# Probabilities of two of four groups transposed in 32x32 blocks by VectorE and regrouped by transfers, in a graph transformer layer

## The chip, the cores and the metric

One Trainium2 chip, 8 cores, each running the same program on its own eighth of the batch; nothing passes between cores. The metric is device time in microseconds (us) of the slowest core, the median of several executions. Engines are called PE (TensorE), DVE (VectorE), ACT (ScalarE), POOL (GpSimd) and SP (SyncE, which here only issues transfers).

## The reference

64 graphs of 128 nodes with 384 features in float32, an adjacency bias per graph (128x128, shared by the 8 heads), one transformer layer with post-normalisation, and at the end a layer norm over input plus output:

```
q, k, v = x @ wq + bq, x @ wk + bk, x @ wv + bv          # 8 heads of 48
attn    = softmax(q k^T / sqrt(48) + adj)                # over the 128 keys
x1      = rmsnorm(x + (attn v) @ wo + bo) * alpha1 + gamma1
y       = rmsnorm(x1 + silu(x1 @ w1 + b1) @ w2 + b2) * alpha2 + gamma2   # 1536 hidden
out     = layernorm(x + y)
```

## The kernel before

A core has 8 graphs, worked in 4 groups (numbered 0 to 3; the change speaks of them as 1 to 4) of two graphs, called tiles 0 and 1 (`TILES` = 2). One group is 256 tokens. Dense products are made from a high and a low part of each operand (hi·hi, hi·lo, lo·hi: three fp32r matmuls per step, `product`, L470 to L481, whose matmuls all stand under L474), so weights and activations are split into `_hi` and `_lo` by ACT, DVE and POOL. The attention matmuls (scores L571, context L594) and the transposes (L581, L617) are plain fp32.

Each engine's program is a list of steps written out by hand: `SYNC_ORDER`, `TENSOR_ORDER`, `SCALAR_ORDER`, `VECTOR_ORDER` and `GPSIMD_ORDER` (L33 to L92). An entry such as `up.0:0-3@3,2,1,6` is the step `up` of group 0, numbers 0 to 3, with the PSUM banks that it takes. An engine does its steps strictly in that order and waits on semaphores inside each; before PE takes a bank it waits until the tile that lay there has been read (`free_bank`, L497). Steps of neighbouring groups are interleaved, so that the attention of group 2 runs among the feed-forward matmuls of group 0, and that of group 3 among those of groups 0 to 2.

Attention of one tile goes as follows. `scores` (L556) makes 8 products of 128x128 in two banks. `add_adj` (L833) adds the bias and writes `probs` [128 queries, 8 heads, 128 keys] in two halves of 4 heads; `maximum` (L849), `exponentials` (L691, one ACT instruction per head) and `normalize_probs` (L863) work on `probs` in place. `transpose_probs` (L574) makes 8 PE transposes into two banks; `evacuate_probsT` copies them to `probsT` [128 keys, 8 heads, 128 queries], heads 0 to 3 by ACT (L700) and 4 to 7 by DVE (L854). `context_step` (L585) multiplies with v. There is one `probs` and one `probsT`: the next tile's `add_adj` waits until the transposes have read `probs` (L841, L843), and the next evacuation waits for the context product. SP's `move_heads` (L394) and `move_context` (L406) are small transfers inside SBUF that regroup heads of 48 rows.

In the feed-forward part `up` (12 steps of 9 matmuls over 256 columns) is followed by ACT's `silu_parts` (L735: a half and a tanh), DVE's `hidden` (L903) and `hidden_high` (L910), and `hidden_low` on POOL (L1035) or DVE (L916). `half_z` and `hT` are rings of 3: the silu part f waits for the low part of f-3 (L739 to L742). `down` has 12 steps of 6 matmuls over 384 columns, which wait for the low parts (L644).

The host hands the kernel x twice, once transposed (`xT_in`, for q, k and v) and once as rows (`x_in`, for the residuals).

Of the kernel before, what the change touches and what calls it, by code (L numbers as in the profile page):

```python
# [10 lines left out]
AX_X = mybir.AxisListType.X  # L11

CORES = 8
# [40 lines left out]
    qk.2:0-2 w_hi.0:3 probsT.0:1 w_hi.0:5 exp.1:0-3 qk.2:3-4 ctxT_hi.0:1 probsT.1:0 w_hi.0:8 exp.1:4-7 qk.2:5
    squares1.0:0-1 qk.3:0-1 ctxT_hi.1:0 w_hi.0:6 qk.3:2-4 probsT.1:1 qk.3:5 x1T_hi.0:0-1 silu.0:0-2 exp.2:0-1
    silu.0:3-4 ctxT_hi.1:1 exp.2:2-3 silu.0:5-6 squares1.1:0 probsT.2:0 silu.0:7-9 exp.2:4-7 squares1.1:1 ctxT_hi.2:0
    silu.0:10-11 exp.3:0-3 x1T_hi.1:0-1 squares2.0:0-1 silu.1:0-1 probsT.2:1 silu.1:2-5 ctxT_hi.2:1 silu.1:6-8
    probsT.3:0 silu.1:9-11 squares1.2:0 exp.3:4 ctxT_hi.3:0 squares1.2:1 exp.3:5-7 x1T_hi.2:0-1 squares2.1:0-1
# [5 lines left out]
    add_adj.0:2-3 max.0:2-3 w_lo.0:4 norm.0:2-3 ctxT_lo.0:0 w_lo.0:2 probsT.0:1 add_adj.1:0-1 max.1:0-1 w_lo.0:3
    norm.1:0-1 v.1:0 ctxT_lo.0:1 w_hi.0:7 v.1:1 probsT.1:0 add_adj.1:2-3 max.1:2-3 residual1.0:0 xT_split.3:0 norm.1:2
    residual1.0:1 norm.1:3 w_lo.0:5 ctxT_lo.1:0 x1_scaled.0:0-1 x1.0:0 w_lo.0:6 x1.0:1 probsT.1:1 w_lo.0:8
    x1T_lo.0:0-1 add_adj.2:0 max.2:0 add_adj.2:1 hidden.0:0 max.2:1 hidden_hi.0:0 hidden.0:1 v.2:0 hidden_hi.0:1 v.2:1
    hidden.0:2-3 hidden_hi.0:2-3 residual1.1:0 norm.2:0-1 ctxT_lo.1:1 hidden.0:4 hidden_hi.0:4 hidden.0:5-6
    hidden_hi.0:5-6 add_adj.2:2-3 max.2:2-3 hidden.0:7 probsT.2:0 hidden.0:8-9 x1_scaled.1:0 hidden_hi.0:7-8
    residual1.1:1 norm.2:2-3 ctxT_lo.2:0 hidden.0:10 x1_scaled.1:1 hidden_hi.0:9 hidden_lo.0:8 hidden_hi.0:10  # L70
    hidden_lo.0:9 hidden.0:11 hidden_lo.0:10 hidden_hi.0:11 add_adj.3:0 max.3:0 add_adj.3:1 max.3:1 probsT.2:1
    x1.1:0-1 x1T_lo.1:0-1 y2.0:0 norm.3:0 z.0:0 y2.0:1 norm.3:1 z.0:1 hidden.1:0 out.0:0 hidden.1:1-2 hidden_hi.1:0-2
    v.3:0 probsT.3:0 add_adj.3:2 hidden.1:3 out.0:1 hidden_hi.1:3 hidden.1:4-5 hidden_hi.1:4 max.3:2 hidden_hi.1:5
    hidden.1:6-7 hidden_hi.1:6 v.3:1 hidden_hi.1:7 ctxT_lo.2:1 add_adj.3:3 max.3:3 hidden.1:8-10 hidden_hi.1:8-10
    hidden_lo.1:8-9 hidden.1:11 residual1.2:0 hidden_lo.1:10 hidden_hi.1:11 residual1.2:1 y2.1:0 x1_scaled.2:0-1
    ctxT_lo.3:0 x1.2:0-1 norm.3:2-3 x1T_lo.2:0-1 y2.1:1 z.1:0 hidden.2:0-1 z.1:1 hidden_hi.2:0 probsT.3:1
    hidden_hi.2:1 hidden.2:2-3 hidden_hi.2:2-3 hidden.2:4 hidden_hi.2:4 ctxT_lo.3:1 hidden.2:5 residual1.3:0
    hidden.2:6 hidden_hi.2:5-6 out.1:0 hidden.2:7-8 hidden_hi.2:7-8 residual1.3:1 hidden_lo.2:8 x1_scaled.3:0
    hidden.2:9-10 x1_scaled.3:1 out.1:1 hidden_hi.2:9 hidden.2:11 hidden_hi.2:10-11 hidden_lo.2:9-10 x1.3:0-1 y2.2:0
    x1T_lo.3:0-1 hidden.3:0-1 hidden_hi.3:0-1 y2.2:1 hidden.3:2 hidden_hi.3:2 hidden.3:3 hidden_hi.3:3 hidden.3:4  # L80
    hidden_hi.3:4 hidden.3:5-6 hidden_hi.3:5-6 z.2:0 hidden.3:7-8 hidden_hi.3:7 z.2:1 hidden_hi.3:8 hidden.3:9
    hidden_lo.3:8 hidden_hi.3:9 hidden.3:10 hidden_lo.3:9 hidden_hi.3:10 hidden.3:11 hidden_hi.3:11 hidden_lo.3:10
    out.2:0-1 y2.3:0 last.3:1 z.3:0 y2.3:1 z.3:1 out.3:0-1
# [22 lines left out]
def build(nc, xT_d, x_d, adj_d, watt_d, w1_d, w2_d, cols_d, rows_d, ident_d, out_d):  # L106
# [25 lines left out]
    with ExitStack() as ctx:  # L132
# [229 lines left out]
        def _(sp):  # L362
# [92 lines left out]
            for k in range(KD):  # L455
# [3 lines left out]
                "x1": load_x1, "x_gamma2": load_x_gamma2, "heads": move_heads, "ctx": move_context, "out": store,  # L459
# [7 lines left out]
        def _(pe):  # L467
# [117 lines left out]
            def context_step(g, t):  # L585

                pe.wait_ge(pt_evacuated0.sem, pt_evacuated0.at(g, t + 1))
                pe.wait_ge(pt_evacuated1.sem, pt_evacuated1.at(g, t + 1))
                if t == 0:
                    pe.wait_ge(v_evacuated.sem, v_evacuated.at(g, TILES))  # L590
                free_bank("context", g, t)
                for h in range(HEADS):
                    c, odd = divmod(h, 2)
                    done = nc.tensor.matmul(  # L594
                        bank("context", g, t)[64 * odd : 64 * (odd + 1), tokens(c)],
                        v[:, t, h, :], probsT[:, odd * HALF + c, :], start=True, stop=True,
                    )
# [73 lines left out]
        def _(act):  # L671
# [5 lines left out]
            def evacuate_qk(g, n):  # L677
# [454 lines left out]
```

## Time and profile before

| | us |
|---|---|
| median of 3 runs | 199.68 (199.65 to 200.12) |
| the profiled execution: its own time | 199.85 |
| its span, first to last instruction, slowest core (core 4) | 198.0 |
| spans of the 8 cores | 195.3 to 198.0 |
| PE busy | 186.3 |
| ACT busy | 109.6 |

The profiled execution's time is 1.85 us more than its span; that part lies outside all instructions. A view by line gives for each group of instructions how many there are and the mean duration of one. PE's matmuls overlap, so durations of PE don't add up: for PE the chain of work that ended last, in order of time, says how long a run of matmuls occupied the engine.

### The profile page before, as it was taken

How to read it: one execution, taken by the hardware profiler on the slowest of the kernel's cores; microseconds unless marked ns; L12 is line 12 of the kernel's file. 1: busy time of each engine (PE TensorE's matmuls, PEld its weight loads, DVE VectorE, ACT ScalarE, POOL GpSimd, SP SyncE). 2: the span in 40 equal slices, each digit the busy share in tenths (PEclk: the TensorE clock that was granted, in tenths of full speed). 3: DMA queues.
4: the chain of work that ended last, by engine and by line, in shares of the span. 5: the costliest groups of instructions: out<-in, count | busy, mean ns of one | idle time of the engine just before them, and what ended most of it. 6: DMA issues, size and time to landing. Idle time of an engine off the chain costs nothing.

```text
span 198.0 us, 3965 instructions; the slowest of 8 cores (195.3 to 198.0 us)
## 1 busy us (share of the span) xinstructions
PE 186.3 (94%) x1450; PEld 180.5 (91%) x1450; DVE 147.9 (75%) x320; ACT 109.6 (55%) x319; POOL 75.6 (38%) x84
## 2 busy tenths in 40 slices
PE   7699989999999999999999999999999999999960
PEld 6689979999999999999999999999999899999950
DVE  1283599899999779979685987489787652799454
ACT  3263588984964698945454564827377014863110
POOL 2000012305343374215257480614983520674651
PEclk9999999999999999999999999999999999999997
DMA  5966995476840202400001230000201400002202
GB/s 109 244 194 179 225 297 168 110 239 193 302 135 1 79 3 38 129 23 1 0 2 45 69 140 12 0 20 3 81 20 40 122 3 0 3 0 79 79 0 79
DMA packets 9843, 17.17 MB, mean 87 GB/s; under 512 B 1248, under 2 KB 7648, under 8 KB 9824
## 3 DMA queue, kind: packets, MB, share of 16 engines
q1 hardware_dynamic: 9824, 16.92, 29.4%
q8 instruction: 11, 0.18, 0.4%
q14 instruction: 8, 0.07, 0.1%
HBM read 13.77 MB, written 1.57 MB: 77 GB/s over the span
## 4 chain that ended last, share of the span: by engine, by line
PE 81%; DMA 7%; DVE 3%; ACT 2%; SPq 2%; POOL 2%; issue 1%; POOLq 0%; ACTq 0%
PE psum L474 67%; PE psum L594 4%; DMA stage<-watt_in 4%; PE psum L581 3%; PE psum L571 3%; DMA xT<-xT_in 3%; PE psum L523 2%; PE psum L617 1%; ACT qkT L689 1%; POOL hT_lo L1037 1%; SPq L401 1%; DVE probs L868 1%; DVE xT_lo L798 0%; DVE y L970 0%; ACT w_hi L675 0%
## 5 line engine op out<-in xcount | busy, mean ns | idle before, releaser
L1037 POOL TENSOR_TENSOR hT_lo<-hT,hT_hi 128x256 fp32r<-128x256 f32 x36 | 29.8, 837 | 43.1 <-DVE hT_hi L914 43.1
L474 PE MATMUL psum<-x1T_hi,w_hi 128*128 128x256 f32 x162 | 45.9, 284 | 0.0
L474 PE MATMUL psum<-x1T_lo,w_hi 128*128 128x256 f32 x162 | 45.3, 280 | 0.0
L474 PE MATMUL psum<-x1T_hi,w_lo 128*128 128x256 f32 x162 | 45.3, 280 | 0.0
L743 ACT ACTIVATE half_z<-psum,cols_scaled 128x256 f32<-128x256 f32 x48 | 22.5, 469 | 24.7 <-PE psum L474 11.7
L906 DVE SCALAR_TENSOR_TENSOR hT<-hT,half_z 128x256 f32<-128x256 f32 x48 | 24.5, 523 | 11.7 <-ACT hT L747 11.2
L474 PE MATMUL psum<-w_hi,hT_hi 128*128 128x384 f32 x96 | 32.8, 342 | 0.4 <-POOL hT_lo L1037 0.4
L474 PE MATMUL psum<-w_hi,hT_lo 128*128 128x384 f32 x96 | 32.3, 337 | 0.0
L474 PE MATMUL psum<-w_lo,hT_hi 128*128 128x384 f32 x96 | 32.3, 337 | 0.0
L474 PEld LDWEIGHTS psum<-x1T_hi,w_hi 128*128 128x128 f32 x162 | 30.4, 188 | 0.5 <-issue 0.3
L474 PEld LDWEIGHTS psum<-x1T_hi,w_lo 128*128 128x128 f32 x162 | 30.5, 188 | 0.0
L474 PEld LDWEIGHTS psum<-x1T_lo,w_hi 128*128 128x128 f32 x162 | 30.4, 188 | 0.0
L695 ACT ACTIVATE probs<-probs,neg_max 128x128 f32<-128x128 f32 x64 | 24.8, 389 | 5.2 <-DVE neg_max L852 5.2
L747 ACT ACTIVATE hT<-half_z 128x256 f32<-128x256 f32 x48 | 20.1, 418 | 1.5
L1047 POOL TENSOR_TENSOR rstd<-mean_square,minus_half 128x1 f32<-128x1 f32 x16 | 11.8, 752 | 22.3 <-ACT psum L758 14.6
L1003 POOL TENSOR_TENSOR w_lo<-stage,w_hi 128x384 fp32r<-128x384 f32 (+1 forms) x3 | 5.5, 1855 | 35.2 <-DVE w_hi L803 35.2
L474 PEld LDWEIGHTS psum<-w_hi,hT_hi 128*128 128x128 f32 x96 | 18.1, 188 | 0.9 <-issue 0.7
L474 PEld LDWEIGHTS psum<-w_lo,hT_hi 128*128 128x128 f32 x96 | 18.1, 189 | 0.0
L474 PEld LDWEIGHTS psum<-w_hi,hT_lo 128*128 128x128 f32 x96 | 18.1, 188 | 0.0
L808 DVE TENSOR_TENSOR w_lo<-stage,w_hi 128x1536 fp32r<-128x1536 f32 (+2 forms) x12 | 13.6, 1151 | 2.4 <-ACT w_hi L765 2.4
L675 ACT CAST w_hi<-stage 128x384 fp32r<-128x384 f32 (+2 forms) x12 | 11.5, 967 | 6.7 <-DMA stage<-w_in 3.4
L914 DVE CAST hT_hi<-hT 128x256 fp32r<-128x256 f32 x48 | 14.3, 320 | 0.7 <-PE psum L474 0.4
(104 smaller groups left out, 393.6 us busy)
## 6 DMA issues: line engine op xcount, KB each, us to landing
stage<-w_in SPq DMA_DIRECT2D x6, 768.0 KB, 9.1
stage<-watt_in SPq DMA_DIRECT2D x8, 192.0 KB, 6.3
x<-x_in SPq DMA_DIRECT2D x4, 384.0 KB, 3.5
x_gamma<-x_in SPq DMA_DIRECT2D x4, 384.0 KB, 3.6
out<-y SPq DMA_DIRECT2D x8, 192.0 KB, 1.9
xT<-xT_in SPq DMA_DIRECT2D x3, 384.0 KB, 5.1
rows<-rows_in SPq DMA_DIRECT2D x1, 960.0 KB, 7.4
stage<-watt_in SPq DMA_DIRECT2D x2, 384.0 KB, 7.6
```

The source lines that it names most:

```text
L474: done = nc.tensor.matmul(out, left[a](step), right[b](step), start=first and n == 0 and m == 0, stop=last and n == len(steps) - 1 and m == 2,
L571: done = nc.tensor.matmul(bank("scores", g, t, odd)[:, tokens(c)], q, k, start=True, stop=True)
L594: done = nc.tensor.matmul(bank("context", g, t)[64 * odd : 64 * (odd + 1), tokens(c)], v[:, t, h, :], probsT[:, odd * HALF + c, :], start= ...
L675: nc.scalar.copy(w_hi[:, unit, at], stage[:, unit % STAGES, at]).then_inc(hi_done[name, k].sem, 1)
L695: done = nc.scalar.activation(probs[:, j, :], probs[:, j, :], ACT.Exp, bias=neg_max[:, j : j + 1], accum_out=exp_sum[:, j : j + 1])
L743: nc.scalar.activation(half_z[:, f % RING, :], bank("up", g, f)[:, 0:NT], ACT.Identity, bias=cols_scaled[:, KD + f : KD + f + 1], scale=0. ...
L747: nc.scalar.activation(hT[:, f % RING, :], half_z[:, f % RING, :], ACT.Tanh).then_inc(tanh_done.sem, 1)
L808: nc.vector.tensor_tensor(w_lo[:, unit, at], stage[:, unit % STAGES, at], plain(w_hi[:, unit, at]), ALU.subtract).then_inc(lo_done[name, k ...
L906: nc.vector.scalar_tensor_tensor(hT[:, f % RING, :], hT[:, f % RING, :], 1.0, half_z[:, f % RING, :], ALU.add, ALU.mult).then_inc(hT_done. ...
L914: nc.vector.tensor_copy(hT_hi[:, f, :], hT[:, f % RING, :]).then_inc(hT_hi_done.sem, 1)
L1037: nc.gpsimd.tensor_tensor(hT_lo[:, f, :], hT[:, f % RING, :], plain(hT_hi[:, f, :]), ALU.subtract).then_inc(hT_lo_by_pool.sem, 1)
L1047: nc.gpsimd.tensor_tensor(rstd[:, norm, t : t + 1], mean_square[:, norm, t : t + 1], minus_half[:, :], ALU.pow).then_inc(rstd_done.sem, 1)
```

## The change

For groups 2 and 3 (`TURNED`) PE no longer transposes the probabilities and nobody evacuates them. Instead:

- the host orders the keys in `xT_in` of these groups so that position 4r+j holds token 32j+r. v comes out in that order of rows; `evacuate_qk` puts q and k back into token order by reading its bank in another pattern (same number of elements);
- `probs` of these groups is laid out as [queries, 4 quarters of the keys, 8 heads, 32 keys];
- DVE's new step `turn` transposes all 32x32 blocks of one half of `probs` (128x512) in place, two per tile;
- SP's new step `cross` issues four transfers per tile: query quarter i, 32 partitions of `probs`, goes to `probsT[:, i]`, all 128 partitions, 128 KB each;
- `context` waits for these transfers, and so does the next tile's `add_adj`.

`probsT` has the layout [keys, 4 query quarters, heads, 32] for all groups, so the evacuations of groups 0 and 1 write in another pattern and the context products of all groups read 4 runs of 32 columns. All five orders are rewritten, with PE's banks.

PE's order, two lines of before and those of after for groups 0 to 3 (first line: its beginning):

```diff
-    v.3:0@5 qk.3:4-5@2,4 x1T.0:0-1@3,2 scores.2:0@1,6 context.1:1@4 up.0:0-3@3,2,1,6 attention_out.1:0@3 up.0:4-5@2,1
-    scores.2:1@7,0 up.0:6-7@6,2 probsT.2:0@1,6 up.0:8-10@4,3,1 attention_out.1:1@2 up.0:11@7 v.3:1@4 context.2:0@0
...
+    v.0:0-1@0,1 qk.1:0@2 scores.0:0-1@3,4,5,6 qk.1:1-5@7,0,2,3,4 probsT.0:0@7,0 qk.2:0-3@2,3,1,5 context.0:0@4
...
+    scores.2:0-1@5,0,2,3 context.1:1@4 x1T.0:0-1@1,5 attention_out.1:0@0 up.0:0-11@1,5,7,6,1,5,7,4,6,1,5,2
+    attention_out.1:1@7 down.0:0@3 v.3:0@4 down.0:1 context.2:0@6 scores.3:0-1@0,7,1,5 down.0:2-5 down.0:6@2 down.0:7
+    x1T.1:0-1@6,0 down.0:8-11 up.1:0-3@7,6,0,7 context.2:1@6 attention_out.2:0@3 up.1:4-5@0,7 v.3:1@2
+    up.1:6-11@0,6,7,0,1,5 attention_out.2:1@6 down.1:0@7 context.3:0@0 down.1:1-5 down.1:6@4 down.1:7-8 x1T.2:0@1
+    down.1:9 x1T.2:1@2 down.1:10-11 up.2:0-2@5,3,0 attention_out.3:0@6 context.3:1@7 up.2:3-11@1,2,4,5,3,0,1,2,4
```

DVE's order after, around the new steps:

```diff
+    x1_scaled.0:0-1 probsT.1:1 x1.0:0-1 add_adj.2:0-1 max.2:0 x1T_lo.0:0-1 max.2:1 v.2:0-1 norm.2:0-1 turn.2:0-1
+    hidden.0:0-2 hidden_hi.0:0 ctxT_lo.1:1 hidden_hi.0:1-2 hidden.0:3 hidden_hi.0:3 hidden.0:4 add_adj.2:2-3
+    hidden_hi.0:4 max.2:2-3 hidden.0:5-6 hidden_hi.0:5-6 norm.2:2 residual1.1:0 hidden.0:7-8 hidden_hi.0:7-8
+    residual1.1:1 norm.2:3 turn.2:2 hidden_lo.0:8 turn.2:3 hidden.0:9-10 hidden_hi.0:9-10 hidden_lo.0:9 hidden.0:11
...
+    x1T_lo.1:1 norm.3:0-1 y2.0:1 hidden.1:0-1 hidden_hi.1:0-1 turn.3:0-1 hidden.1:2-3 hidden_hi.1:2 z.0:0
+    hidden_hi.1:3 ctxT_lo.2:1 z.0:1 hidden.1:4-5 hidden_hi.1:4-5 add_adj.3:2-3 hidden.1:6-7 hidden_hi.1:6 hidden.1:8
```

SP's order after, and the code:

```diff
+    adj.0:0 wo.0:1 xT.1:0 wo.0:2 rows.0:0 heads.0:0-1 ident.0:0 xT.2:0 wo.0:0 w1.0:2 w2.0:1 w1.0:1 heads.1:0-1 w1.0:0
+    adj.1:0 x1.0:0 ctx.0:0-1 xT.3:0 w2.0:2 w2.0:0 rows.0:1 ctx.0:2-3 x_gamma2.0:0 adj.2:0 heads.2:0-1 ctx.1:0-1 x1.1:0
+    heads.3:0-1 cross.2:0 ctx.1:2-3 cross.2:1 adj.3:0 ctx.2:0-1 cross.3:0 ctx.2:2 x1.2:0 ctx.2:3 ctx.3:0 out.0:0
+    x_gamma2.1:0 ctx.3:1 out.0:1 cross.3:1 x1.3:0 ctx.3:2-3 x_gamma2.2:0 out.1:0-1 x_gamma2.3:0 out.2:0-1 out.3:0-1
...
+    QUARTERS = 4
+    TURNED = range(2, G)
...
+        def probs_read(g, t):
+            if g in TURNED:
+                return crossed.sem, crossed.at(g - TURNED[0], 16 * QUARTERS * (t + 1))
+            return pt_done.sem, pt_done.at(g, t + 1)
...
+            def cross_probs(g, t):
+                sp.wait_ge(turned.sem, turned.at(g - TURNED[0], 2 * (t + 1)))
+                if t > 0:
+                    sp.wait_ge(ctx_done.sem, ctx_done.at(g, t))
+                else:
+                    sp.wait_ge(ctx_done.sem, ctx_done.at(g - 1, TILES))
+                size = P // QUARTERS
+                for i in range(QUARTERS):
+                    sp.dma_start(probsT[:, i, :, :], probs[i * size : (i + 1) * size, :, :]).then_inc(crossed.sem, 16)
...
+            def turn_probs(g, n):
+                t, half = divmod(n, 2)
+                dve.wait_ge(probs_done.sem, probs_done.at(g, 2 * (t + 1)))
+                part = probs[:, half * HALF : (half + 1) * HALF, :].rearrange("p h n -> p (h n)")
+                nc.vector.transpose(part, part).then_inc(turned.sem, 1)
...
-                pe.wait_ge(pt_evacuated0.sem, pt_evacuated0.at(g, t + 1))
-                pe.wait_ge(pt_evacuated1.sem, pt_evacuated1.at(g, t + 1))
+                if g in TURNED:
+                    pe.wait_ge(*probs_read(g, t))
+                else:
+                    pe.wait_ge(pt_evacuated0.sem, pt_evacuated0.at(g, t + 1))
+                    pe.wait_ge(pt_evacuated1.sem, pt_evacuated1.at(g, t + 1))
...
-                        v[:, t, h, :], probsT[:, odd * HALF + c, :], start=True, stop=True,
+                        v[:, t, h, :], probsT[:, :, odd * HALF + c, :], start=True, stop=True,
...
+                tile, out = bank("qk", g, n)[:, 0:NT], qkT[:, g % 2, n, :]
+                if g in TURNED:
+                    tile = tile.rearrange("p (t r j) -> p t j r", t=TILES, j=QUARTERS)
+                    out = out.rearrange("p (t j r) -> p t j r", t=TILES, j=QUARTERS)
...
+    turned = np.arange(G) % (G // CORES) >= 2
+    key_order = [32 * j + r for r in range(32) for j in range(4)]
+    x_by_key[turned] = x_by_key[turned][:, :, key_order]
```

## Rows read from the trace of the kernel before

**Rows 1.** The page, busy time, its share of the span and instructions.
```profile
PE 186.3 (94%) x1450; PEld 180.5 (91%) x1450; DVE 147.9 (75%) x320; ACT 109.6 (55%) x319; POOL 75.6 (38%) x84
```

**Rows 2.** The page, busy tenths in 40 slices and PE's granted clock.
```profile
PE   7699989999999999999999999999999999999960
...
PEclk9999999999999999999999999999999999999997
```

**Rows 3.** The page, chain that ended last, shares by engine.
```profile
PE 81%; DMA 7%; DVE 3%; ACT 2%; SPq 2%; POOL 2%; issue 1%; POOLq 0%; ACTq 0%
```

**Rows 4.** What PE waited for: line, releaser, us in total, times, longest.
```profile
PE psum L581 <- issue: 0.9, 1, 0.9
...
PE psum L474 <- POOL hT_lo L1037: 0.4, 1, 0.4
```

**Rows 5.** The chain in order of time: start us, us, what.
```profile
18.62 6.13 DMA xT<-xT_in
...
27.27 0.70 DVE probs L868
...
28.67 3.19 PE psum L474 x27
...
64.25 8.12 PE psum L474 x63
...
75.79 0.87 PE psum L581 x8
...
86.17 1.02 PE psum L581 x8
...
95.14 11.57 PE psum L474 x84
106.70 0.87 PE psum L581 x8
...
136.98 0.87 PE psum L581 x8
```

**Rows 6.** By line and form: engine, operation, out<-in, shapes xcount | busy us, mean ns | idle before.
```profile
L1037 POOL TENSOR_TENSOR hT_lo<-hT,hT_hi 128x256 fp32r<-128x256 f32 x36 | 29.8, 837 | 43.1 <-DVE hT_hi L914 43.1
L695 ACT ACTIVATE probs<-probs,neg_max 128x128 f32<-128x128 f32 x64 | 24.8, 389 | 5.2 <-DVE neg_max L852 5.2
L906 DVE SCALAR_TENSOR_TENSOR hT<-hT,half_z 128x256 f32<-128x256 f32 x48 | 24.5, 523 | 11.7 <-ACT hT L747 11.2
...
L914 DVE CAST hT_hi<-hT 128x256 fp32r<-128x256 f32 x48 | 14.3, 320 | 0.7 <-PE psum L474 0.4
...
L868 DVE TENSOR_TENSOR probs<-probs,inv_sum 128x512 f32<-128x512 f32 x16 | 11.6, 727 | 0.5
...
L852 DVE TENSOR_REDUCE neg_max<-probs 128x4 f32<-128x512 f32 x16 | 10.5, 678 | 0.2
...
L594 PE MATMUL psum<-probsT,v 128*64 128x128 f32 x128 | 8.8, 279 | 0.0
...
L581 PE MATMUL psum<-ident,probs 128*128 128x128 f32 x64 | 8.6, 275 | 1.0 <-issue 0.9
...
L861 DVE COPY probsT<-psum 128x512 f32<-128x512 f32 x8 | 5.5, 684 | 0.4 <-PE psum L581 0.3
...
L707 ACT COPY probsT<-psum 128x512 f32<-128x512 f32 x8 | 4.6, 580 | 1.2 <-PE psum L581 1.2
```

**Rows 7.** Windows of core 4: us, busy (x) by engine, PEclk, DMA share, GB/s.
```profile
50.00:60.00 10.00, 10.00 (x84) 9.66 (x81) 9.90 (x16) 7.88 (x27) 3.01 (x3) 1.00 0.63 211
...
70.00:90.00 20.00, 20.00 (x174) 19.21 (x173) 17.39 (x42) 14.91 (x51) 7.12 (x9) 1.00 0.19 48
```

**Rows 8.** Transfers issued from 60 to 150 us: queue, count, KB each, us to landing.
```profile
out<-y SPq DMA_DIRECT2D x3, 192.0 KB, 1.9
ctxT<-ctxT SPq DMA_DIRECT2D x10, 48.0 KB, 2.2
qkT_last<-qkT SPq DMA_DIRECT2D x2, 96.0 KB, 2.6
```

**Rows 9.** SP in order of time: start us, us, line, issue, count.
```profile
75.87 1.23 SPq L412 DMA_DIRECT2D ctxT<-ctxT  x2
```

More of the change, by code:

```diff
@@ new lines @@
+    scores.1:0@7,6 qk.2:4@0 probsT.0:1@4,2 v.1:0-1@3,1 qk.2:5@5 v.2:0-1@7,6 context.0:1@0 probsT.1:0@2,5
+    attention_out.0:0@4 scores.1:1@3,1 context.1:0@2 qk.3:0-2@5,0,3 attention_out.0:1@1 qk.3:3-5@5,0,3 probsT.1:1@4,1
+    scores.2:0-1@5,0,2,3 context.1:1@4 x1T.0:0-1@1,5 attention_out.1:0@0 up.0:0-11@1,5,7,6,1,5,7,4,6,1,5,2
+    attention_out.1:1@7 down.0:0@3 v.3:0@4 down.0:1 context.2:0@6 scores.3:0-1@0,7,1,5 down.0:2-5 down.0:6@2 down.0:7
+    x1T.1:0-1@6,0 down.0:8-11 up.1:0-3@7,6,0,7 context.2:1@6 attention_out.2:0@3 up.1:4-5@0,7 v.3:1@2
@@ L54 @@
[L54 to L58, printed above, removed]
@@ L64 @@
[L64 to L68, printed above, removed]
@@ L69 @@
[L69 to L83, printed above, removed]
+    xT_split.1:0 v.0:0 add_adj.0:0 max.0:0 add_adj.0:1 max.0:1 xT_split.2:0 norm.0:0-1 v.0:1 w_lo.0:2 add_adj.0:2
@@ new lines @@
+    max.0:2 w_hi.0:0 add_adj.0:3 probsT.0:0 max.0:3 norm.0:2 w_lo.0:5 ctxT_lo.0:0 norm.0:3 w_lo.0:4 add_adj.1:0-1
+    max.1:0-1 probsT.0:1 w_lo.0:3 norm.1:0-1 xT_split.3:0 v.1:0-1 w_hi.0:7 probsT.1:0 residual1.0:0 ctxT_lo.0:1
+    add_adj.1:2 max.1:2 add_adj.1:3 max.1:3 w_lo.0:6 norm.1:2 w_lo.0:8 residual1.0:1 norm.1:3 ctxT_lo.1:0
+    x1_scaled.0:0-1 probsT.1:1 x1.0:0-1 add_adj.2:0-1 max.2:0 x1T_lo.0:0-1 max.2:1 v.2:0-1 norm.2:0-1 turn.2:0-1
+    hidden.0:0-2 hidden_hi.0:0 ctxT_lo.1:1 hidden_hi.0:1-2 hidden.0:3 hidden_hi.0:3 hidden.0:4 add_adj.2:2-3
@@ new lines @@
+    hidden_hi.0:4 max.2:2-3 hidden.0:5-6 hidden_hi.0:5-6 norm.2:2 residual1.1:0 hidden.0:7-8 hidden_hi.0:7-8
+    residual1.1:1 norm.2:3 turn.2:2 hidden_lo.0:8 turn.2:3 hidden.0:9-10 hidden_hi.0:9-10 hidden_lo.0:9 hidden.0:11
+    ctxT_lo.2:0 hidden_lo.0:10 hidden_hi.0:11 x1_scaled.1:0-1 x1.1:0-1 add_adj.3:0-1 max.3:0-1 x1T_lo.1:0 y2.0:0
+    x1T_lo.1:1 norm.3:0-1 y2.0:1 hidden.1:0-1 hidden_hi.1:0-1 turn.3:0-1 hidden.1:2-3 hidden_hi.1:2 z.0:0
+    hidden_hi.1:3 ctxT_lo.2:1 z.0:1 hidden.1:4-5 hidden_hi.1:4-5 add_adj.3:2-3 hidden.1:6-7 hidden_hi.1:6 hidden.1:8
@@ new lines @@
+    hidden_hi.1:7 max.3:2 v.3:0 max.3:3 v.3:1 hidden_hi.1:8 out.0:0 hidden_lo.1:8 residual1.2:0 hidden.1:9-11
+    residual1.2:1 hidden_hi.1:9-11 hidden_lo.1:9-10 x1_scaled.2:0 ctxT_lo.3:0 x1.2:0 x1_scaled.2:1 norm.3:2-3 x1.2:1
+    out.0:1 y2.1:0 x1T_lo.2:0 turn.3:2 x1T_lo.2:1 turn.3:3 y2.1:1 z.1:0 hidden.2:0-1 z.1:1 hidden_hi.2:0-1 hidden.2:2
+    hidden_hi.2:2 hidden.2:3-4 hidden_hi.2:3-4 hidden.2:5 ctxT_lo.3:1 hidden.2:6 hidden_hi.2:5 residual1.3:0
+    hidden.2:7 hidden_hi.2:6-7 hidden.2:8-9 hidden_hi.2:8 out.1:0 hidden_hi.2:9 hidden_lo.2:8-9 hidden.2:10
@@ L84 @@
+    residual1.3:1 hidden.2:11 hidden_hi.2:10-11 hidden_lo.2:10 out.1:1 x1_scaled.3:0 y2.2:0 x1_scaled.3:1 x1.3:0-1
+    z.2:0 x1T_lo.3:0-1 y2.2:1 hidden.3:0 hidden_hi.3:0 z.2:1 hidden.3:1-2 hidden_hi.3:1-2 hidden.3:3-4 hidden_hi.3:3-4
+    hidden.3:5 hidden_hi.3:5 hidden.3:6 hidden_hi.3:6 hidden.3:7-8 hidden_hi.3:7-8 hidden_lo.3:8 hidden.3:9
+    hidden_hi.3:9 hidden.3:10 hidden_lo.3:9 hidden.3:11 hidden_hi.3:10-11 hidden_lo.3:10 out.2:0-1 last.3:1 y2.3:0
+    z.3:0 y2.3:1 z.3:1 out.3:0-1
 """
@@ L222, in build @@
         pt_done = signal("pt_done", TILES)
+        turned = signal("turned", 2 * TILES)
+        crossed = signal("crossed", 16 * QUARTERS * TILES)
         ctx_done = signal("ctx_done", TILES)
@@ L458, in _ @@
                 "ident": load_ident, "rows": load_rows, "wo": load_wo, "w1": load_w1, "w2": load_w2, "xT": load_xT, "adj": load_adj,
[L459 removed]
+                "x1": load_x1, "x_gamma2": load_x_gamma2, "heads": move_heads, "ctx": move_context, "cross": cross_probs, "out": store,
             }
@@ L688, in evacuate_qk @@
                     bias, scale = col("bk", c), 1.0
-                nc.scalar.activation(qkT[:, g % 2, n, :], bank("qk", g, n)[:, 0:NT], ACT.Identity, bias=bias, scale=scale).then_inc(qk_evacuated.sem, 1)
+                tile, out = bank("qk", g, n)[:, 0:NT], qkT[:, g % 2, n, :]
+                if g in TURNED:
+                    tile = tile.rearrange("p (t r j) -> p t j r", t=TILES, j=QUARTERS)
+                    out = out.rearrange("p (t j r) -> p t j r", t=TILES, j=QUARTERS)
+                nc.scalar.activation(out, tile, ACT.Identity, bias=bias, scale=scale).then_inc(qk_evacuated.sem, 1)
             def exponentials(g, n):
@@ L695, in exponentials @@
                     done = nc.scalar.activation(
-                        probs[:, j, :], probs[:, j, :], ACT.Exp, bias=neg_max[:, j : j + 1], accum_out=exp_sum[:, j : j + 1])
+                        probs_of(g, slice(j, j + 1)), probs_of(g, slice(j, j + 1)), ACT.Exp, bias=neg_max[:, j : j + 1], accum_out=exp_sum[:, j : j + 1])
                 if quarter % 2 == 1:
@@ L706, in evacuate_probsT @@
                     act.wait_ge(ctx_done.sem, ctx_done.at(g - 1, TILES))
-                nc.scalar.copy(probsT[:, 0:HALF, :], heads_of(bank("probsT", g, t, 0))).then_inc(pt_evacuated0.sem, 1)
+                nc.scalar.copy(by_heads(probsT[:, :, 0:HALF, :]), in_quarters(heads_of(bank("probsT", g, t, 0)))).then_inc(pt_evacuated0.sem, 1)
             def context_hi(g, t):
@@ L840, in add_adj @@
                 if t > 0:
-                    dve.wait_ge(pt_done.sem, pt_done.at(g, t))
+                    dve.wait_ge(*probs_read(g, t - 1))
                 elif g > 0:
-                    dve.wait_ge(pt_done.sem, pt_done.at(g - 1, TILES))
+                    dve.wait_ge(*probs_read(g - 1, TILES - 1))
+                size = P // QUARTERS
                 nc.vector.tensor_tensor(
-                    probs[:, heads, :], heads_of(bank("scores", g, t, half)),
-                    adj[:, t : t + 1, :].to_broadcast([P, HALF, P]), ALU.add,
+                    probs_of(g, heads), in_quarters(heads_of(bank("scores", g, t, half))),
+                    adj[:, t, :].rearrange("p (j r) -> p j r", j=QUARTERS).unsqueeze(1).to_broadcast([P, HALF, QUARTERS, size]), ALU.add,
                 ).then_inc(scores_biased.sem, 1)
```

61 lines of the change are left out of this document (32 added, 29 removed).

## The prediction

> **What bounds the kernel now.** I read the page first. PE is busy 94% of the span, DVE 75%, ACT 55% [rows 1]. In the 40 slices of 4.95 us PE stands at 9 from the seventh slice on except the last two, and the granted clock at 9 tenths or more until the last slice [rows 2]: from about 30 us on PE is fed without gaps at the upper of its two clocks, 2.4 GHz. The chain that ended last is 81% PE [rows 3]. The waits of PE say how little is left between its matmuls: behind the first 15 us there are 0.9 us before the first transposes of the probabilities and 0.4 us for a low part of the hidden layer late in the kernel [rows 4]. So what is taken from PE's own work between 28 and 150 us shortens the kernel by that much, as long as the others keep up; what is taken from DVE or ACT there gains nothing by itself. DVE is the one that might not keep up: it is busy 9.90 of 10 us from 50 to 60 and 17.39 of 20 us from 70 to 90 [rows 7].
>
> **The change part by part.**
>
> PE loses the transposes of four tiles, 32 instructions. The chain shows all four as pieces of PE's own line of work, at 75.79, 86.17, 106.70 and 136.98 us: 0.87 + 1.02 + 0.87 + 0.87 = 3.63 us [rows 5]. All other PE work stays in number; it is only reordered.
>
> A row and a page differ on what a transpose costs. The row of its line gives 275 ns for one (32 of them would be 8.8 us) [rows 6], but eight of them occupy 0.87 us in the chain, 0.109 us each, so the durations overlap and only 0.109 counts [rows 5]. The Trainium skill, "TensorE: Matmul & The Clock Gate", Part 4: PE-mode transpose, puts a transpose at about 275 ns in a kernel's context, mostly access latency; taken as the price of each, that would be 32 x 0.275 = 8.8 us, against 3.6 by the spacing. It is a rival below.
>
> The context products read their moving operand in 4 runs of 32 columns instead of one of 128. They take 16 instructions and 279 ns each, also overlapped [rows 6]. No row shows such a read. Bounds: nothing, and, if each run cost as much as a matmul's spacing again (0.064 us over 128 matmuls, from a chain piece of 1.02 us per tile), 8 us for all groups. I take 0, since the columns are as many and the runs of scores and projections too are pieces of wider tiles. A gain is excluded: nothing is left out.
>
> ACT loses four evacuations of 580 ns and DVE four of 684 ns [rows 6]: 2.3 and 2.7 us off the path. The reordered read of q and k on ACT (12 evacuations in the two groups) I cost at 0, at most twice its half microsecond, hidden in ACT's idle 45%.
>
> DVE gains eight `turn`s of 128x512. The trace has none. The nearest rows are the maximum over 128x512, 678 ns, and the scaling in place, 727 ns [rows 6]. Bounds: 0.32 us (the 128x256 cast's time, were blocks moved at double rate) and 1.45 us (two passes of the scaling). I take 0.7, as for any other pass over 512 columns: 5.6 us, less 2.7 for the evacuations, so DVE is busy some 2.9 us more. The Trainium skill, "VectorE: DVE Perf Modes", The three transpose paths, gives 311 ns for a 128x128 tile in bf16; four such would be 1.24 us per `turn` and 9.9 in all, near my upper bound, and no row here can check it.
>
> SP gains 16 issues. Two issues of the context's transfers inside SBUF take 1.23 us [rows 9], so four take 2.5. From issue to landing 48 KB took 2.2 us and 96 KB 2.6 [rows 8]; 192 KB stores to memory took 1.9. For 128 KB I take 2.8. The last of four starts 1.85 after the first: a `cross` takes 4.7 us (bounds: 1.9 + 1.9 = 3.8 if size costs nothing; 4 x 2.8 = 11.2 if they went one after another). Behind it on SP stand the context's transfers, whose readers on PE come 4 us and more later, and from 60 us on the transfer engines are busy under a fifth of the time [rows 7], so nothing else is held up.
>
> What the path of a tile loses and gains: before, transposes (0.87) and evacuation (0.68), 1.6 us; after, two `turn`s and a `cross`, 6.1 us. Is the extra 4.5 us covered? I place PE's steps in the new order. Steps of `qk` and `up` take 3.19 / 3 = 1.06 us, and from the piece of 84 matmuls (54 of `up` at 0.118, 30 of `down`) a `down` step is 1.04 us and an attention output or v, 9 matmuls, 1.56 [rows 5]. `up` of group 0 began at 64.25; ahead of it now stand one scores (1.1) and one attention output (1.56) more and one v (1.56) less, so it begins near 65 and ends near 77.7. Context of tile 0 of group 2 comes four steps and 5.2 us later, at about 83. Its probabilities: exponentials from 64 on ACT, eight at 0.39, to 67; normalised and turned by 69.2; crossed by 73.9. Nine microseconds of cover. The later three have at least as much: two wait anyway for the context before them, because `probsT` is single, and 12 to 15 us of feed-forward matmuls stand between two contexts.
>
> The tight wait is another: `add_adj` of the next tile on DVE now needs the transfers landed. In group 2 it stands behind five `hidden`, four `hidden_hi` and a `ctxT_lo`. By durations (0.52, 0.32, 0.69 [rows 6]) these reach to 69.2 + 4.6 = 73.8, and by ACT's ring, which must wait for POOL's low part (0.84), to about 74.3. The transfers land at 73.9: just in time. The same picture holds once more in group 3, where `add_adj.3:2` follows `hidden_hi.1:5`. If DVE stalls there, what queues behind are the hidden parts, then POOL, ACT's ring of 3, and PE's next bank; PE has about 0.8 us of lead there (bank 6 of `up.0:8` is wanted near 73.5, freed near 72.7). So I expect stalls between 0 and 1 us in all.
>
> The head changes too. PE now has five steps of `qk` (5.3 us) instead of a v and three `qk` (4.7) between the first scores and the first transposes, where it idled 0.9 us until the normalised probabilities came at 27.97; those came late since DVE sat before the split of xT, which landed at 24.75 after 6.13 us [rows 5]. The split is still ahead of them. I expect 0.5 of the 0.9 back. The weights of the feed-forward part are loaded no later than before. The end of the kernel, from the last `down` on, is the same.
>
> Sum on the profiled execution: 199.85 - 3.63 (transposes) - 0.5 (head) + 0.6 (late transfers, banks) = 196.3. The profiled execution lies 0.17 above the median of the runs, so 196.15 for the median; I say 196.2.
>
> **The rivals.**
>
> A. The transfers decide: slower than before. A `cross` takes longer than the 4.7 us, since each transfer draws 128 KB out of only 32 partitions. DVE then stands at `add_adj.2:2`, at `add_adj.3:0` (behind the transfers of the tile before) and at `add_adj.3:2`. Cover is 0.4 us on DVE and 0.8 on PE at each. At 8 us per `cross` each costs PE 3.3 - 1.2 = 2.1, in all 6.3: 202.5. It makes the change a loss when 3 x (t - 4.7 - 1.2) passes 3.8, so above 7.2 us. For it: the slots before `add_adj` are short and DVE is nearly full there [rows 7]. Against it: 96 KB inside SBUF landed in 2.6 us, and four may fly together.
>
> B. VectorE becomes the bound and eats the gain: `turn` at 1.45 us adds 8 x 0.75 = 6 us to DVE; where DVE is full (the two halves in front of `hidden.0:0`, and those of tile 1) PE waits 1.5 - 0.8 per pair, some 3 us over four pairs with their followers: 199.2, no change. For it: no row bounds a transpose from above, and DVE's fullest stretches are where it would fall. Against it: every row over 512 columns is 0.68 to 0.73. The figure of the Trainium skill given above speaks for it.
>
> C. PE gets back more than the spacing, 275 ns a transpose: 199.7 - 8.8 = 190.9. Against it is the chain itself.
>
> D. The gain is there but partly given back by the new orders: banks, a late weight or v, or the contexts' reads: 1 to 2.5 us of PE idle in many small waits, 197.2 to 198.8. For it: all five orders are new, and DVE is 9.90 of 10 busy in the stretch where the weights of the feed-forward part are split [rows 7]; against it, the same kind of order left PE only 1.3 us idle after the first 15.
>
> **How the numbers follow.** The forecast, 195.3 to 197.0, has 0.54; D 0.22; B 0.09; A 0.12; C 0.02; that something is off with the sum elsewhere 0.01. A difference under 0.3%, 0.6 us, can't be told from none in a measurement of this kernel. Faster than 199.1: forecast, C, nearly all of D, a third of B, 0.79; within: most of B and the mild end of A, 0.09; slower than 200.3: 0.12. The range leaves out C and A beyond its mild end, and takes B in: 195.1 to 199.6.
>
> **What would show it.** Right: L581 has 32 PE instructions; PE busy about 3.6 us lower, and PE's waits after 30 us under 1.5 us in all; `turn` at 0.6 to 0.8 us; from the first issue of a `cross` to the last landing 4 to 5 us. Wrong: waits of DVE at `add_adj` for transfers, of over 1 us, followed by waits of ACT for low parts and of PE for banks (A, B); context matmuls spaced wider than 0.064 us; a PE idle of over 1.5 us at the head; or a granted clock below the upper level in slices where it now stands there.

## The result and the profile after

The changed kernel takes 195.02 us (median of 6 runs, 194.35 to 195.78), the kernel before 199.73 beside it: a ratio of 0.9753, with a 95% interval of 0.9729 to 0.9777. In two later comparisons on other occasions it took 195.23 against 200.10 (0.9751, interval 0.9719 to 0.9782) and 194.48 against 199.61 (0.9747, 0.9732 to 0.9762). The gain is 4.7 to 5.1 us; 3.5 were forecast, and the measured time lies just below the range given (195.1 to 199.6). Executions in which the cores of one die ran slower than the others are left out of every median, and where the profiled execution was such a one (transposes ahead of the contexts), only the undisturbed cores 4 to 7 are read.

The page of the changed kernel: busy time, then the shares of the chain that ended last.

```profile
PE 182.2 (95%) x1418; PEld 176.7 (92%) x1418; DVE 153.0 (79%) x324; ACT 107.8 (56%) x315; POOL 73.4 (38%) x84
...
PE 88%; DMA 5%; ACT 1%; issue 1%; SPq 1%; DVE 0%; POOLq 0%; POOL 0%; ACTq 0%
```

PE has 1418 matmuls instead of 1450 and 4.1 us less busy time [rows 1]. DVE has 5.1 us more, of which turns less evacuations are 2.6 and passes that kept their number but grew longer the rest (the casts of the hidden part 354 ns where [rows 6] has 320). Its part of the chain went from 3% to nothing [rows 3]: more work on DVE, none of it on the path.

What PE waited for (line, releaser, us in total, times, longest), all of it, on the slowest core:

```profile
PE psum L541 <- DVE probs L1025: 1.1, 1, 1.1
PE psum L558 <- DVE xT_hi L827: 0.9, 1, 0.9
PE psum L558 <- ACT w_hi L807: 0.9, 1, 0.9
PE psum L509 <- ACT qkT L731: 0.5, 1, 0.5
PE psum L606 <- DMA qkT_last<-qkT: 0.3, 1, 0.3
```

L541 and L558 lie in the first 10 us. Both waits of [rows 4] are gone: the 0.9 us before the first transposes and the 0.4 us for POOL's low part. In the kernel before, the first stands on two of the eight cores and the second on every one; in the changed kernel neither stands on any.

The changed kernel by line and form (out<-in, shapes, count, busy us and mean ns, idle before) shows the price of the parts:

```profile
L887 DVE TENSOR_TENSOR probs<-psum,adj 128x512 f32<-128x512 f32 x16 | 10.5, 683 | 4.4 <-PE psum L606 2.8 <-DMA probsT<-probs 1.1 <-DMA adj<-adj_in 0.5
...
L632 PE MATMUL psum<-probsT,v 128*64 128x128 f32 x128 | 8.8, 279 | 0.0
...
L921 DVE STREAM_TRANSPOSE probs<-probs 128x512 f32<-128x512 f32 x8 | 5.4, 696 | 0.1
...
L616 PE MATMUL psum<-ident,probs 128*128 128x128 f32 x32 | 4.2, 274 | 0.0
```

A `turn` is 696 ns, where I took 700. The context products take 279 ns before and after [rows 6], and 16 of them still occupy 1.02 us in the chain below: the 4 runs of 32 columns cost nothing. The bias add of one tile waits 1.1 us for the transfers (0.5 to 1.3 on the eight cores), as foreseen for `add_adj.2:2`. That PE doesn't feel it is shown further down, by the run with almost no turns and transfers.

Some pieces of the chain in order of time (start us, us, what), where [rows 5] has the transposes:

```profile
63.07 19.54 PE psum L509 x147
82.61 1.02 PE psum L632 x16
83.64 1.99 PE psum L606 x32
...
102.15 14.44 PE psum L509 x105
116.59 1.02 PE psum L632 x16
117.61 8.52 PE psum L509 x48
```

From 63 to 82.6 us PE runs 147 matmuls in one piece; before, that stretch was cut by scores and transposes. Context of tile 0 of group 2 begins at 82.6, where I placed it at 83.

The crossings of the first and of the last tile, in the timeline of SP's queue (start us, us, line, count):

```profile
69.05 3.56 SPq L449 DMA_DIRECT2D probsT<-probs  x4
...
129.59 2.53 SPq L449 DMA_DIRECT2D probsT<-probs  x4
```

and the page's line for all 16 such issues (count, KB each, median us to landing):

```profile
probsT<-probs SPq DMA_DIRECT2D x16, 128.0 KB, 2.8
```

For the last tile four issues take 2.5 us and the last transfer lands 2.7 after its issue, about as taken: 4.6 us from the first issue to the last landing. For the first tile the same issues take 3.6 us and the whole 5.9 (5.3 to 6.1 on the eight cores), more than the 4.7 of the forecast and the 4 to 5 of its signs; the two between take 5.1 and 5.5 on this core. From the last landing to the context that reads it there are 7.6, 11.3, 8.8 and 0.4 us for the four tiles. The forecast gave nine to the first and at least as much to the others; the last, which lands at about 134.2 and is read at 134.62, has 0.4 (0.4 to 0.5 on the eight cores).

### The profile page after: what moved, and what is told of

It is laid out like the page before. It is cut to its first block, busy times and chain, and to the rows that moved or that the text cites. A ratio compares the mean times of both kernels' runs of the same rounds, so it can differ in the third digit from the quotient of the medians.

```text
span 192.6 us, 3904 instructions; the slowest of 8 cores (190.6 to 192.6 us)
## 1 busy us (share of the span) xinstructions
PE 182.2 (95%) x1418; PEld 176.7 (92%) x1418; DVE 153.0 (79%) x324; ACT 107.8 (56%) x315; POOL 73.4 (38%) x84
## 4 chain that ended last, share of the span: by engine, by line
PE 88%; DMA 5%; ACT 1%; issue 1%; SPq 1%; DVE 0%; POOLq 0%; POOL 0%; ACTq 0%
PE psum L509 74%; PE psum L632 4%; PE psum L606 4%; DMA xT<-xT_in 4%; PE psum L558 2%; PE psum L616 2%; DMA qkT_last<-qkT 2%; PE psum L655 1%; ACT qkT L731 1%; POOLq L133 0%; SPq L425 0%; POOL rstd L1098 0%; ACT y L795 0%; DVE y L1021 0%; SPq L487 0%
## 5 line engine op out<-in xcount | busy, mean ns | idle before, releaser
L1088 POOL TENSOR_TENSOR hT_lo<-hT,hT_hi 128x256 fp32r<-128x256 f32 x36 | 28.9, 815 | 41.3 <-DVE hT_hi L965 41.3
L957 DVE SCALAR_TENSOR_TENSOR hT<-hT,half_z 128x256 f32<-128x256 f32 x48 | 23.7, 509 | 8.9 <-ACT hT L789 8.6
L965 DVE CAST hT_hi<-hT 128x256 fp32r<-128x256 f32 x48 | 15.6, 354 | 0.3
L1098 POOL TENSOR_TENSOR rstd<-mean_square,minus_half 128x1 f32<-128x1 f32 x16 | 9.9, 624 | 13.6 <-ACT psum L763 7.2
```

Source lines behind the costliest of these rows:

```text
L957: nc.vector.scalar_tensor_tensor(hT[:, f % RING, :], hT[:, f % RING, :], 1.0, half_z[:, f % RING, :], ALU.add, ALU.mult).then_inc(hT_done. ...
L965: nc.vector.tensor_copy(hT_hi[:, f, :], hT[:, f % RING, :]).then_inc(hT_hi_done.sem, 1)
L1088: nc.gpsimd.tensor_tensor(hT_lo[:, f, :], hT[:, f % RING, :], plain(hT_hi[:, f, :]), ALU.subtract).then_inc(hT_lo_by_pool.sem, 1)
L1098: nc.gpsimd.tensor_tensor(rstd[:, norm, t : t + 1], mean_square[:, norm, t : t + 1], minus_half[:, :], ALU.pow).then_inc(rstd_done.sem, 1)
```

## Where the 4.8 us come from, read from all eight cores

The same measure for both kernels: the time from the start of the first matmul of the main part (v.0:0) to the end of the last one, and within it what the starts of PE's matmuls lie apart beyond their usual spacing (0.1175 us for 256 columns, 0.173 for 384, 0.109 for a transpose, 0.064 for context and 0.068 for scores). It is worked out from the starts in the traces. Means of the eight cores in the profiled execution, in us; the changed kernel was profiled three times.

| | before | changed, three profiles |
|---|---|---|
| first to last matmul of the main part | 175.6 | 170.6, 171.2, 170.8 |
| beyond spacing, to 30 us | 0.87 | 0.46, 0.67, 0.58 |
| 30 to 62 us | 0.87 | 0.91, 1.00, 1.01 |
| 62 to 100 us | 0.63 | 0.23, 0.51, 0.21 |
| 100 to 145 us | 0.89 | 0.77, 0.76, 0.78 |
| 145 to 165 us | 0.76 | 0.08, 0.08, 0.08 |

The difference is 4.8 us. Of it 3.5 is the spacing of the 32 transposes that PE no longer does. The rest, 1.3 us, is time that PE lost before and no longer loses: 0.7 at the late stall (145 to 165 us), 0.3 at the head, and 0.3 net in between (0.3 and 0.1 less from 62 to 145 us, 0.1 more from 30 to 62). Part of that last 0.3 is not stalls but changes from one kind of matmul to another, of which PE has 58 now and had 70.

## The experiments

**What a PE transpose costs where PE is full.** 32 transposes of the identity, which nothing reads, were put into the up steps of group 3, in the changed kernel and in the one before:

```diff
                 free_bank("up", g, f)
+                if g == 3 and 3 <= f < 11:
+                    for c in range(4):
+                        nc.tensor.transpose(bank("up", g, f)[:, tokens(c)], ident[:, :], ident[:, :])
```

> The changed kernel with 32 PE transposes of the identity in group 3's up steps 3 to 10 (four in each bank before its matmuls, overwritten), where nothing crosses and PE is fed without gaps. This prices the transposes' PE time alone: 3.5 us more than the changed kernel (198.6) by a spacing of 0.109 us. Then of the change's 4.8 us some 1.3 are the new orders, that is stalls of before that are gone. If it is 4.3 or more, as in the run where the same dummies stood before the contexts, all but half a microsecond is the transposes' own price.

> The kernel before with the same 32 PE transposes in the same place: the same surcharge as in the changed kernel if it is PE's own time, 3.5 us more than before, 203.4. If before hid PE work there: less.

Measured: 198.10 us, 0.9928 of before (0.9914 to 0.9943), beside 0.9747 for the changed kernel: 3.6 us more. In the kernel before: 202.84, ratio 1.0170 (1.0154 to 1.0186), 3.2 us more by the medians and 3.4 by the ratio. That is 0.10 to 0.11 us each, while the row gives each a duration of 272 ns. The row and the chain of the changed kernel with them, core 1:

```profile
L670 PE MATMUL psum<-ident 128*128 128x128 f32 x32 | 4.8, 272 | 0.0
```

```profile
163.43 0.44 PE psum L670 x4
163.87 1.07 PE psum L509 x9
164.94 0.44 PE psum L670 x4
```

So the spacing is the price, rival C is out, and the first term of the sum stands: 3.5 of the 4.8 us are PE time that the transposes took. The changed kernel with these 32 does as much PE work as the kernel before and is still 0.7% faster: 1.4 us (1.1 to 1.7) come from the new orders and not from the transposes, which agrees with the 1.3 of the table. The Trainium skill's figure of some 275 ns in a kernel's context ("TensorE: Matmul & The Clock Gate", Part 4: PE-mode transpose) agrees with the duration in the row. As a price it would have given 8.8 us (an estimate from the page), which the run excludes.

**The same 32 transposes ahead of the contexts.**

```diff
                 free_bank("context", g, t)
+                if g in TURNED:
+                    for c in range(HEADS):
+                        nc.tensor.transpose(bank("context", g, t)[:, tokens(c % HALF)], ident[:, :], ident[:, :])
```

> The changed kernel, with 8 PE transposes of the identity into the context's bank ahead of each context of groups 2 and 3 (32 in all; overwritten, nothing reads them). If a transpose costs its spacing and PE has no slack: 32 x 0.109 = 3.5 us more than the changed kernel, 198.5. By their own 275 ns: 8.8 more, 203.8. If PE has slack there: less than 3.

Measured: 199.58 us, 0.9971 of before (0.9951 to 0.9991), 4.4 us more than the changed kernel beside it. Each piece of 8 in the chain is 0.87 us, so 3.5 of the 4.4 is the same price. The rest is a wait of the last context for its crossing, which the changed kernel does not have: 0.8 to 1.3 us on cores 4 to 7. On core 7 of this run, what PE did ahead of the last context, in the chain:

```profile
126.94 1.85 DVE x_b L1004
...
132.91 3.68 DMA probsT<-probs
136.58 0.04 issue
136.63 1.09 PE psum L632 x8
```

and what POOL did meanwhile (start us, us, line, what, idle before):

```profile
126.54 1.84 POOL L1085 TENSOR_TENSOR x_gamma<-x_gamma,rows 128x768 f32<-128x768 f32 x1 [3.24 <-DMA x_gamma<-x_in]
```

A DVE pass that takes 0.56 us elsewhere took 1.85, beside POOL's long add, and the last transfer took 3.7 instead of 2.7. On this core the first issue of the last crossing comes 13.6 us behind the start of the context before it, where the changed kernel has 13.1, and from there to the last landing it is 5.6 us instead of 4.6. Those 1.5 us used up the 0.4 of cover and left a wait of 1.1. Why the transfer took longer is not shown.

**Fewer transposes in the kernel before.**

```diff
-                    for c in range(HALF):
+                    for c in range(1 if g > 1 else HALF):
                         done = nc.tensor.transpose(
                             bank("probsT", g, t, half)
```

> The kernel before, but in groups 2 and 3 each bank of transposed probabilities gets one transpose instead of four (8 of 32 stay, 24 are left out; the probabilities of the other heads are then not transposed). Orders, evacuations and waits stay. If a transpose costs its spacing on PE, 0.109 us: 24 x 0.109 = 2.6 us less than before, 197.1 us. If it costs its own 275 ns: 6.6 us less, 193.1. If PE's time there is hidden by something else (the new orders alone brought the gain): no change.

Measured: 198.23 us, ratio 0.9922 (0.9905 to 0.9939): 1.6 us less, not 2.6. The 24 transposes are gone (0.22 us instead of 0.87 in the chain), but all eight cores show a wait that the kernel before does not have:

```profile
PE psum L571 <- ACT half_z L743: 0.6, 1, 0.6
```

and the slowest core's chain leaves PE there (start us, us, what):

```profile
104.60 0.75 DVE hT L906 x2
...
105.64 0.93 POOL hT_lo L1037
...
106.65 0.48 ACT half_z L743
...
107.48 0.47 ACT half_z L743
...
108.08 1.16 PE psum L571 x16
```

Scores of group 3 wait for a bank that holds an up step, and that bank waits for the chain ACT, DVE, POOL, ACT of the hidden part. By the measure of the table above PE lost 0.6 us more than before between 62 and 100 us and 0.5 between 100 and 145. So in the old orders another limit took back 1.0 of the 2.6 us. In the new orders this wait stands on no core, and there 32 transposes are worth their full 3.5 us: shortening PE's work and moving the scores and bias adds belong together. My sum had taken this for granted.

**The head and the late stall, taken out of the kernel before.** For the head, PE does five steps of q and k ahead of the first transposes and DVE evacuates v.0:0 first; for the late stall, three DVE steps go behind the last hidden parts. The steps of ACT, POOL and PE that hang on them move along and are not shown:

```diff
-... scores.0:0-1@3,4,5,6 v.1:0@7 qk.1:1-3@2,3,4 probsT.0:0@2,3 qk.1:4-5@4,0 qk.2:0@3
+... scores.0:0-1@3,4,5,6 qk.1:1-5@2,7,0,3,4 probsT.0:0@2,0 v.1:0@7 qk.2:0@3
...
-... residual1.3:1 hidden_lo.2:8 x1_scaled.3:0 hidden.2:9-10 x1_scaled.3:1 out.1:1 hidden_hi.2:9 hidden.2:11
-... hidden_hi.2:10-11 hidden_lo.2:9-10 x1.3:0-1
+... hidden_lo.2:8 x1_scaled.3:0 hidden.2:9-10 hidden_hi.2:9 hidden.2:11 hidden_hi.2:10-11 hidden_lo.2:9-10
+... residual1.3:1 out.1:1 x1_scaled.3:1 x1.3:0-1
```

> The kernel before with the head's order as in the changed one: v.0:0 ahead of the first bias on DVE, five steps of q and k on PE between the first scores and the first transposes of the probabilities, the v after them. If the head is the term that was set too low: about 1.2 us less than before (198.5), with PE's wait of 0.9 us before the first transposes gone. If my term of 0.5 us was right: 199.2, and the extra gain lies elsewhere.

> The kernel before with the late stall taken away: on DVE the residual, scaling and layer norm steps residual1.3:1, x1_scaled.3:1 and out.1:1 go behind the last hidden parts of group 2, with the steps that hang on them on ACT, POOL and PE (x1T.3 behind down.2:9). If the late wait for POOL's low part is a separate part of the gain that I left out: 0.4 to 0.7 us less than before (199.0 to 199.3) and no wait of PE for hT_lo in any core. If the wait only moves to another step: no change.

> The kernel before with both edits, head and late. If the two add up: 0.9 to 1.2 us less than before, 198.5 to 198.8, and with the transposes' 3.6 that is the whole gain of the change (4.7). If the gain beside the transposes comes from elsewhere (banks, hand-overs between kinds of matmul): less than 0.5 us.

Measured: the head alone 199.67 us, ratio 0.9996 (0.9983 to 1.0010); the late steps alone 200.60, 1.0043 (1.0028 to 1.0059); both 200.61, 1.0047 (1.0029 to 1.0064). None gains; I had expected 0.4 to 1.2. Where the time went is visible. With the head edit PE's loss to 30 us fell from 0.87 to 0.67 and that from 30 to 62 rose from 0.87 to 1.44. With the late edit the wait for POOL is gone and another, larger one stands in its place, on all eight cores:

```profile
PE psum L474 <- DVE x1T_lo L898: 1.3, 1, 1.3
```

The input of the last up steps, x1 transposed, now comes late. So neither edit took a stall out of the old orders by itself. That the new orders as a whole lose 1.3 us less is measured (the table, and the 1.4 us above); which of their many moves does it is not settled.

**Turns and crossings almost left out.** The block transposes take 32 columns of 512 and one transfer of four is issued:

```diff
-                for i in range(QUARTERS):
+                for i in range(1):
...
-                nc.vector.transpose(part, part).then_inc(turned.sem, 1)
+                nc.vector.transpose(part[:, 0:32], part[:, 0:32]).then_inc(turned.sem, 1)
```

> The changed kernel with the block transposes of 32 columns instead of 512 and one transfer per tile instead of four (the probabilities of groups 2 and 3 are neither transposed nor moved in full). If both are hidden behind PE in the changed kernel: no change, 195.1, within 0.3 us. If DVE's wait of 0.5 to 1.3 us for the transfers reaches PE: 0.5 to 1.5 us less.

Measured: 194.76 us, ratio 0.9758 (0.9741 to 0.9776), beside 0.9747 for the changed kernel: no difference. Eight DVE passes of 696 ns were cut to 197 ns and 12 of 16 transfers left out, for nothing. In the changed kernel turns and crossings are hidden behind PE, DVE's wait at `add_adj.2:2` included.

**How thin the cover is: longer crossings.** Each transfer in two of 64 KB:

```diff
...
+                    for half in range(2):
+                        heads = slice(half * HALF, (half + 1) * HALF)
+                        sp.dma_start(probsT[:, i, heads, :], quarter[:, :, heads, :]).then_inc(crossed.sem, 16)
```

> The changed kernel, each of the four transfers of a tile in two of 64 KB (4 heads each): eight issues of 0.62 us, so a crossing takes some 7.2 us instead of 4.7. Rival A put the cover at 1.2 us per crossing, with 3 crossings that matter: 3 x (2.5 - 1.2) = 3.9 us more than the changed kernel, 198.9. If the next tile's bias add can be late without reaching PE, since ACT and POOL still have work queued: under 1 us more, 195 to 196.

Measured: 200.80 us, ratio 1.0027 (0.9993 to 1.0061): 5.6 us more than the changed kernel, even above the 3.9 that I had worked out from rival A's cover. Waits of core 1 (line, releaser, us in total, times, longest):

```profile
PE psum L659 <- DVE probs L891: 2.0, 1, 2.0
PE psum L636 <- DMA probsT<-probs: 1.6, 1, 1.6
...
PE psum L513 <- DVE probs L891: 1.3, 1, 1.3
```

These stand on all eight cores, at 0.8 to 2.0, 1.5 to 1.6 and 0.7 to 1.4 us. Only the third is rival A's mechanism as written: at 76 us the bias add (L891) stood for its transfers, and PE stood for it. The second I had ruled out, the last context waiting for its own crossing. It is the 0.4 us of cover again: a crossing takes 2.0 us more (6.6), and 1.6 of them reach PE. The first has a different reason. PE's transposes of x1 wait for a bank of scores that the bias add of group 3 must read, and on the same core that bias add waits for its adjacency values, not for a crossing:

```profile
94.98 1.29 DVE L891 TENSOR_TENSOR probs<-psum,adj 128x512 f32<-128x512 f32 x2 [2.48 <-DMA adj<-adj_in]
```

Their load stands behind the eight longer issues on SP's queue:

```profile
86.16 5.04 SPq L453 DMA_DIRECT2D probsT<-probs  x8
91.24 0.58 SPq L402 DMA_DIRECT2D adj<-adj_in  x1
```

On the slowest core of the changed kernel this load is issued at 87.66 and lands 0.8 us before the bias add begins. So what a crossing delays is also whatever SP issues behind it.

**A dearer turn.** A second pass over each half:

```diff
+                nc.vector.tensor_tensor(part, part, part, ALU.max).then_inc(doubled.sem, 1)
+                dve.wait_ge(doubled.sem, doubled.at(g - TURNED[0], n + 1))
                 nc.vector.transpose(part, part).then_inc(turned.sem, 1)
```

> The changed kernel with a second pass over each half of the probabilities on DVE ahead of its transpose (maximum with itself, values unchanged): eight passes of 0.7 us more. Rival B put the price at some 3 us in all, 198. If DVE's idle time between the tiles takes it in: under 1 us more, 195 to 196.

Measured: 202.20 us, ratio 1.0112 (1.0074 to 1.0151), 7.0 us more than the changed kernel, more than double rival B's 3. PE's largest waits on core 0:

```profile
PE psum L510 <- DVE ctxT L928: 1.8, 1, 1.8
PE psum L510 <- DVE x1T_lo L952: 1.7, 1, 1.7
```

PE stands for what DVE does behind the longer turns (1.2 to 2.1 us for ctxT on the eight cores, 1.7 to 2.0 for x1T_lo on seven of them): rival B's mechanism. The eight passes took 8.7 us on this core, not 5.6, since some were stretched. DVE in order of time, core 0 (start us, us, line, what):

```profile
68.51 2.22 DVE L922 TENSOR_TENSOR probs<-probs 128x512 f32<-128x512 f32 x1
70.77 0.71 DVE L924 STREAM_TRANSPOSE probs<-probs 128x512 f32<-128x512 f32 x1
71.40 0.65 DVE L922 TENSOR_TENSOR probs<-probs 128x512 f32<-128x512 f32 x1
```

and POOL beside it:

```profile
68.04 2.14 POOL L1065 TENSOR_TENSOR x<-x,rows 128x768 f32<-128x768 f32 x1 [2.61 <-DMA x<-x_in]
```

## Why the prediction missed

Step by step, by its own terms:

- **Transposes, 3.63 us.** Right. The added transposes price 32 of them at 3.2 to 3.6 us, and not by their durations.
- **Turn, cross and context reads.** 0.7, 4.7 us and nothing were taken; 0.696, 4.6 to 5.9 and nothing came. (The upper bound of 8 us for the reads counted one more spacing per matmul, where four runs in place of one would be three more.) DVE's wait at `add_adj.2:2` was there and stayed off the path, as the run with almost no turns and transfers shows.
- **Head, 0.5 us back.** Nearly right: the mean loss of PE to 30 us went from 0.87 to 0.57.
- **The term that failed: 0.6 us added for late transfers and banks.** It has the wrong sign. From 30 to 165 us PE lost 3.15 us beyond its spacing before and 2.14 on average after, 1.0 less where the sum had 0.6 more. The added stalls were feared for the stretch around `add_adj.2:2` and `add_adj.3:2`; from 62 to 145 us PE lost 0.4 us less, not more, and the only rise is 0.1 us before 62.
- **What was missing from that term: the late stall.** [rows 4] shows 0.4 us for POOL's low part, and by starts of matmuls PE lost 0.76 us there on average over the cores. I read it, put it at nothing in the sum, and never placed the end of group 2 in the new order. After the change 0.08 is left. The last residual, its squares and x1T.3 stand later in the new order, but moving them in the old order only put a larger wait in its place, so what removed it stays open. With the 3.5 us of the transposes and the 0.3 of the head, the 1.0 makes up the 4.8; the sum had 3.63 + 0.5 - 0.6 = 3.5.
- **Cover of the later crossings.** "The later three have at least as much", nine microseconds, was wrong for the last tile. I subtracted matmuls between the two contexts (17 us) and forgot the chain beside them: context evacuated on ACT, eight exponentials, squares and POOL's power for x1, two normalisations, the layer norm's steps and the splits of x1T around the two turns on DVE, then the transfers, 16.6 us in all. It did no harm to the time forecast and would have at 0.5 us more. This wait, the load behind the crossing on SP's queue and the stretched DVE passes are why both slower rivals were priced too low (3.9 and 3 us against 5.6 and 7.0).

What made the change a gain at all was rated rightly, PE's own time; the cost of being wrong about its conditions was not.

## What to carry to other kernels

On an engine that is fed without gaps, an operation is worth its spacing in the chain, and it gives that back only as far as the next limit: in the old orders 24 transposes less gave 1.6 of 2.6 us, while in the refitted order nothing of it was held back. For each new wait, subtract the full chain of every engine between its ends, not just the work of the engine that waits; here one crossing had 0.4 us left where the shortcut said nine. Look also at what stands behind a new transfer on its queue. When all orders of a schedule are new, go through the old stalls one by one and place each in the new order, rather than carrying them over and adding a reserve.

## What the runs showed of the hardware

- A DVE pass with two inputs in SBUF stands while POOL works on a long one. The maximum over 128x512 took 0.65 us alone and 2.22 us when POOL's add over 128x768 had begun 0.5 us before it; it ended 0.55 us after POOL's. Scaling of 128x384 took 0.56 and 1.85. The block transpose, which has one input, took 0.67 to 0.71 us on all eight cores of the changed kernel, also where two of them ran from 67.72 to 69.03 us beside the same add of POOL (67.45 to 69.40). The Trainium skill, "SBUF — State Buffer", SBUF: two separate sides, says that VectorE and GpSimd hold one pair of ports as an exclusive lock for a whole instruction when VectorE has two SBUF inputs and GpSimd reads SBUF. These rows agree.
- A block transpose over 128x512 in fp32 is one instruction of 696 ns (128x32: 197 ns), as dear as a maximum or a scaling of that size. Four tiles at the 311 ns that the Trainium skill gives for one in bf16 ("VectorE: DVE Perf Modes", The three transpose paths) would have been 1.24 us, an estimate from the page; the measurement decides, 0.70.
- 128 KB from 32 partitions to 128 land 2.8 us after the issue, 64 KB after 2.1, beside 2.2 for 48 KB and 2.6 for 96 KB in [rows 8]. No transfer of 128 KB out of all partitions stands beside them, so what the narrow source costs is not measured by itself. Four issues in a row held SP's queue for 2.5 us at the last crossing and for 3.6 at the first.
